# Summing the last destination strip of each pooling from gathered rows, with three table groups in the first pooling

### What does this kernel compute?

```python
# network 0, two layers: pooled over src
pooled = segment_sum(h[dst], src) / deg
# network 1, four layers
agg = segment_sum(h[src], dst) / maximum(deg, 1)
h = relu(h @ Ws + agg @ Wn + b)
# network 2: messages, summed over dst
messages = concatenate([nodes[src], edge_attr], -1) @ W_message.T
aggregated = segment_sum(messages, dst)
# network 3, two layers (with self loops)
h = elu(segment_sum(ew[:, None] * (h @ W)[s], d) + b)
```

### What does the change do?

Strips 0 to 5 of each pooling over destinations stay dense (`DENSE = 6`). The seventh strip's table pieces and its 196 matmuls are gone. In their place each of its seven blocks of 128 destinations takes a list of up to 18 x 128 edges, read once from the sorted edge list. The source rows of a list (both float16 parts, 512 bytes) are gathered from HBM by indirect DMAs of 128 rows, six to a group, two group buffers; VectorE builds 0/1 matrices (128 edges x 128 destinations) from the edges' destinations, and TensorE multiplies them. 21 such groups are put between the dense pieces of strips 1 to 5. For that the feature rows of every layer are also stored to HBM (`hrows`). Table pieces go through five buffers instead of seven. One function, `layer_chain`, takes the place of `sage_layers`, `conv_layers` and, for the message step, `pool_neighbours`. The first stage finds where each block's list starts, and also sends the kernel down its overflow path if a list is too long. In `pool_with_features` the table groups have three buffers, and the space for it comes from single buffers elsewhere.

```diff
+GT = 18
+GU = 3
+GH = GT // GU
+NGH = GU * US
...
+        if lists:
+            @block.gpsimd
+            def _(pool):
+                for n in range(US):
+                    nc.gpsimd.indirect_dma_start(out=k.glist[:, n, :], out_offset=None, in_=flat,
+                                                 in_offset=bass.IndirectOffsetOnAxis(k.gof[:, n:n + 1], 1),
+                                                 bounds_check=last, oob_is_err=False).then_inc(got.h, 16)
...
 NBUF = 7
+RING = 5
...
+def store_rows(k, sp, rows, parity, b0, b1):
+    sp.dma_start(k.hrows[parity][b0 * P:b1 * P, :].rearrange("(b p) f -> p b f", p=P),
+                 rows[:, b0:b1, :, :].rearrange("p b a f -> p b (a f)")).then_inc(k.sem("hr_out").h, 16)
...
+AHEAD = 3
...
                 for g in range(1, NSG):
-                    if g >= 2:
-                        sp.wait_ge(used.h, used.at(g - 1))
-                        sp.sem_inc(turn.h, 1)
-                    load_turned(k, sp, tbuf, g, g % 2, width(g))
+                    if g >= AHEAD:
+                        sp.wait_ge(used.h, used.at(g - AHEAD + 1))
+                    load_turned(k, sp, tbuf, g, g % AHEAD, width(g))
...
+DENSE = NU - 1
+GATHER_AT = {at: n for n, at in enumerate(sorted([(s, i) for s in range(1, DENSE) for i in (1, 4, 7, 10)] + [(4, 13)]))}
...
+def layer_chain(k, kind, v, dst, layers, at_scale, tbuf, factor=None, out=None):
...
+            @block.gpsimd
+            def _(pool):
...
+                for l in range(L):
+                    pool.wait_ge(hr_out.h, hr_out.at(16 * (len(ROW_STORES) + l * NU)))
+                    for i in range(NGH):
+                        n = l * NGH + i
+                        if n >= 2:
+                            pool.wait_ge(g_used.h, g_used.at(n - 1))
+                        for t in range(GH):
+                            at = 2 * (i % GU * GH + t)
+                            g.indirect_dma_start(out=grow[:, n % 2, t, :], out_offset=None, in_=k.hrows[l % 2],
+                                                 in_offset=bass.IndirectOffsetOnAxis(k.glist[:, i // GU, at:at + 1], 0),
+                                                 bounds_check=bound, oob_is_err=False).then_inc(g_got[n % 2].h, 16)
...
+                def gathered(l, i):
+                    n, b = l * NGH + i, i // GU
...
+                    pe.wait_ge(hot_ok.h, hot_ok.at(n + 1))
+                    pe.wait_ge(g_got[n % 2].h, g_got[n % 2].at(16 * GH * (n // 2 + 1)))
+                    for t in range(GH):
+                        for part in range(2):
+                            mm = T.matmul(to, grow[:, n % 2, t, part * P:(part + 1) * P], hot[:, n % 2, t, :],
+                                          start=(not conv and i % GU == 0 and t == 0 and part == 0),
+                                          stop=(i % GU == GU - 1 and t == GH - 1 and part == 1), skip_group_check=True)
+                    mm.then_inc(g_used.h, 1)
...
+                for l in range(L):
+                    for s in range(DENSE):
+                        for i in range(NH):
...
+                            dense_piece(l, s, i)
...
+                            if (s, i) in GATHER_AT:
+                                h = GATHER_AT[s, i]
+                                gathered(l, h)
...
+                def hots(l, i):
+                    n = l * NGH + i
+                    if n >= 2:
+                        dve.wait_ge(g_used.h, g_used.at(n - 1))
+                    V.tensor_tensor(hot[:, n % 2, :, :], k.iota[:, 0:P].unsqueeze(1).to_broadcast([P, GH, P]),
+                                    k.gdl[:, i // GU, i % GU * GH:(i % GU + 1) * GH].unsqueeze(2).to_broadcast([P, GH, P]),
+                                    ALU.is_equal).then_inc(hot_ok.h, 1)
```

More of the change, by code:

```diff
@@ L598, in build_tables @@
         n_spill = sb("n_spill", [1, 1], I32)
+        blocks = sb("blocks_g", [P, 12], F32)
+        lane = sb("lane_g", [P, 1], F32)
+        excess = sb("excess_g", [P, US], F32)
         degl = sb("degl", [P, NS], F32)
@@ L1137, in turned_view, with turned_done @@
         "p (b j l t) -> p b j l t", b=4, l=P, t=2)[:, 0:n]
-def turned_done(k):
-    for h in range(2):
+def turned_done(k, groups=2):
+    for h in range(groups):
         for b in range(4):
-            k.sem(f"table_in{h * 4 + b}").base += 16 * len([g for g in range(h, NSG, 2) if b < width(g)])
+            k.sem(f"table_in{h * 4 + b}").base += 16 * len([g for g in range(h, NSG, groups) if b < width(g)])
 def split_and_pool(k, v, at, dst, factor, weight=None, own=None, load_factor=True, layer=None, keep=False):
@@ L1175, in _ @@
             if over_src:
-                for i in range(NBUF):
+                for i in range(k.ring):
                     load_piece(k, sp, tbuf, 0, i)
@@ L1179, in _ @@
                 sp.dma_start(k.h_kept, v[:, :]).then_inc(k.sem("v_kept").h, 16)
+            for a, b in ROW_STORES if store else ():
+                sp.wait_ge(lo_ok.h, lo_ok.at(b))
+                store_rows(k, sp, k.hs, 0, 4 * a, min(4 * b, NS))
         @block.vector
@@ L1927 @@
 HALVES = [(0, 4), (4, US)]
[L1930 to L1974, removed]
@@ L1977, in next_rows @@
[L1977 to L1987, removed]
@@ L1990, in rows_part @@
[L1990 to L2006, removed]
@@ L2009, in rows_low @@
[L2009 to L2018, removed]
+DENSE = NU - 1
+LAST_S = NU - 1
+CHUNKS = [(0, 0), (0, 1), (1, 0), (1, 1), (2, 0), (2, 1), (LAST_S, 0), (3, 0), (3, 1), (4, 0), (4, 1), (LAST_S, 1),
+          (5, 0), (5, 1)]
@@ new lines, with chunk_of, chunk_width, blocks_of @@
+TURNS = [0, 1, 2, 3, 4, LAST_S, 5]
+TURN_AT, TURN_LAST_AT, OWN_AT = 2, 12, 12
+GATHER_AT = {at: n for n, at in enumerate(sorted([(s, i) for s in range(1, DENSE) for i in (1, 4, 7, 10)] + [(4, 13)]))}
+def chunk_of(s, q):
+    if s < DENSE:
+        return slice(s * STRIP + q * HALF, s * STRIP + (q + 1) * HALF)
+    return slice((s * US + HALVES[q][0]) * P, (s * US + HALVES[q][1]) * P)
+def chunk_width(s, q):
+    return HALF if s < DENSE else (HALVES[q][1] - HALVES[q][0]) * P
+def blocks_of(s, q):
+    return [s * US + i for i in range(*HALVES[q])]
@@ L2026, in sage_layers @@
     z_full, z_hi, z_lo = k.sem("z_full"), k.sem("z_hi"), k.sem("z_lo")
-    acc = [k.bank[h] for h in range(2)]
-    with table_buffer(k, True) as tbuf, nc.sbuf_tensor(f"hs{k.next()}", [P, NS, 2, P], F16) as hs2:
-        rows = [k.hs, hs2]
-        split_rows(k, v, True, at_scale, layers[0][1], None, tbuf, False)
+    o_T, o_copied, o_out = k.sem("o_T"), k.sem("o_copied"), k.sem("o_out")
+    hr_out, g_set, g_used, hot_ok, gdl_ok = (k.sem(n) for n in ("hr_out", "g_set", "g_used", "hot_ok", "gdl_ok"))
@@ new lines, in layer_chain, with count, before, acc @@
+    g_got = [k.sem(f"g_got{b}", fresh=True) for b in range(2)]
+    turned = {(l, s): l * NU + j for l in range(L) for j, s in enumerate(TURNS)}
+    def count(l, s, q):
+        return l * len(CHUNKS) + CHUNKS.index((s, q)) + 1
+    def before(l, s, q):
+        same = [(m, c[0]) for m in range(L) for c in CHUNKS if c[1] == q]
+        i = same.index((l, s))
+        return None if i == 0 else count(*same[i - 1], q)
+    def acc(s, q):
+        return k.bank[q if s < DENSE else 6 + q][:, 0:chunk_width(s, q)]
@@ new lines, in scale, with turn_bank, events, sb @@
+    def scale(part, l):
+        return k.scales[:, part, at_scale + l:at_scale + l + 1]
+    def turn_bank(q, n):
+        return k.bank[4 + q][:, 0:n * P]
+    def events(l, s):
+        first = (l, s - 1) if s else (l - 1, DENSE - 1)
+        return ([first] if first[0] >= 0 else []) + ([(l, LAST_S)] if s == DENSE - 1 else [])
+    with ExitStack() as own_space:
+        def sb(name, shape, dt):
+            return own_space.enter_context(nc.sbuf_tensor(f"{name}{k.next()}", shape, dt))
+        rows = [k.hs] + ([sb("hs", [P, NS, 2, P], F16)] if L > 1 else [])
+        grow = sb("grow", [P, 2, GH, 2 * P], F16)
+        hot = k.edge_loc[:, :, :, :].rearrange("p c i t -> p (c i t)")[:, 0:2 * GH * P].bitcast(F16).rearrange(
+            "p (b t c) -> p b t c", b=2, c=P)
+        own = [k.own_scaled] + ([sb("own", [P, D], F32)] if conv else [])
+        out_rows = dst[:, :].rearrange("p (b f) -> p b f", f=D)
@@ L2033, in _ @@
             def _(sp):
-                load_strips(k, sp, tbuf, steps)
+                stores = {}
+                for l in range(L - 1):
+                    for j, s in enumerate(TURNS):
+                        piece = (l * DENSE + DENSE - 1) * NH + TURN_LAST_AT if s == LAST_S else (
+                            l * DENSE + s + 1) * NH + TURN_AT
+                        stores[piece + R + 2] = (l, s)
+                for n in range(R, total):
+                    sp.wait_ge(used.h, used.at(n - R + 1))
+                    load_piece(k, sp, tbuf, n // NH % DENSE, n % NH, n % R)
+                    if n in stores:
+                        l, s = stores[n]
+                        sp.wait_ge(z_lo.h, z_lo.at(2 * turned[l, s] + 2))
```

(199 more changed lines are left out.)

308 lines of the change are left out of this document (131 added, 177 removed).

### What does the profiler show before the change?

One profiled execution on the slowest core, in us unless ns is written; L12 is line 12 of the kernel. 1 busy time (PEld: TensorE's weight loads), 2 busy tenths in 40 slices (PEclk: granted clock), 3 DMA queues, 4 the chain that ended last, 5 costly groups with the idle time before them and its releaser, 6 DMA issues. The chain is left out here.

```text
span 3442.0 us, 42796 instructions
## 1 busy us (share of the span) xinstructions
PE 3108.4 (90%) x18237; PEld 1780.0 (52%) x18237; DVE 902.6 (26%) x1697; ACT 733.4 (21%) x1172; POOL 158.3 (5%) x119
## 2 busy tenths in 40 slices
PE   1799789995999689999999999997999768999998
PEld 1688644552444245555555555553555664555554
DVE  6999712223100430100001010004100562111111
ACT  4799611114000410000000000001000472000000
POOL 5000033330000000000000000000000000000000
PEclk6899889997999899999999999999999878999999
DMA  7244699973566045555555555551655102555554
GB/s 245 76 132 132 164 192 155 176 129 79 134 152 143 0 137 140 137 143 142 141 141 141 140 138 144 148 146 47 174 151 152 36 38 79 141 141 142 144 141 134
DMA packets 740822, 453.39 MB, mean 132 GB/s; under 512 B 349204, under 2 KB 736302, under 8 KB 740048
## 3 DMA queue, kind: packets, MB, share of 16 engines
q1 hardware_dynamic: 706290, 412.62, 48.3%
q10 hardware_dynamic: 32702, 31.44, 3.0%
q0 software_dynamic: 1664, 6.92, 0.6%
HBM read 316.30 MB, written 54.34 MB: 108 GB/s over the span
## 5 line engine op out<-in xcount | busy, mean ns | idle before, releaser
L1967 PE MATMUL acc<-tbuf,hs 128*128 128x448 fp8e4 x8232 | 1573.6, 353 | 1.9 <-PEq L1172 1.9
L1967 PEld LDWEIGHTS acc<-tbuf,hs 128*128 128x128 f16 x8232 | 805.7, 98 | 765.0 <-issue 30.1
L1545 PE MATMUL acc<-tbuf,hs 128*128 128x512 fp8e4 (+1 forms) x1300 | 285.7, 373 | 21.7 <-DMA tbuf<-table 21.7
L703 PE MATMUL quad<-K,S 128*128 128x196 bf16 x1568 | 277.0, 249 | 16.0 <-DVE K L643 11.8
L683 ACT ACTIVATE stage<-quad 128x784 fp8e4<-128x784 f32 x392 | 289.4, 828 | 8.8 <-PE quad L703 5.3
L707 PE MATMUL deg<-K,S 128*128 128x196 bf16 x1568 | 275.8, 247 | 0.0
L1427 PE MATMUL acc<-tbuf,hs 128*128 128x512 fp8e4 (+1 forms) x1300 | 266.4, 368 | 0.7 <-issue 0.7
L1275 PE MATMUL acc<-tbuf,hs 128*128 128x448 fp8e4 x1372 | 259.7, 352 | 2.9 <-DVEq L1310 2.9
L2094 DVE SCALAR_TENSOR_TENSOR B<-acc,scales,C 128x448 f32<-128x448 f32 x56 | 38.1, 681 | 805.3 <-PE acc L1967 805.3
L2073 ACT ACTIVATE H<-B,vectors 128x448 f32<-128x448 f32 x56 | 37.4, 668 | 876.6 <-DVE B L2098 876.6
L1275 PEld LDWEIGHTS acc<-tbuf,hs 128*128 128x128 f16 x1372 | 133.7, 98 | 128.7 <-issue 4.6
(11 more groups left out here) (282 smaller groups left out, 1899.4 us busy)
## 6 DMA issues: line engine op xcount, KB each, us to landing
tbuf<-table SPq DMA_DIRECT2D x343, 448.0 KB, 3.5
tbuf<-table SPq DMA_DIRECT2D x343, 336.0 KB, 3.1
table<-stage SPq DMA_DIRECT2D x6, 5488.0 KB, 19.5
feat<-in_edge_attr_dram ACTq DMA_DIRECT2D x27, 448.0 KB, 5.6
C<-factors ACTq DMA_DIRECT2D x2, 3136.0 KB, 11.8
table<-stage SPq DMA_DIRECT2D x2, 2744.0 KB, 12.2
A<-x_kept ACTq DMA_DIRECT2D x1, 3136.0 KB, 10.3
C<-factors SPq DMA_DIRECT2D x1, 3136.0 KB, 11.1
```

Source lines behind the costliest of these rows:

```text
L703: mm = T.matmul(pair[quad % 3][:, at:at + NKEY], S[:, q, i, :], K[:, q, i, :], start=(w % 2 == 0), stop=True, skip_group_check=True)
L1545: mm = T.matmul(acc[g % 2][:, 0:n * P], k.hs[:, j, part, :], counts[:, :, j // 2, :, j % 2], start=(j == 0 and part == 0), stop=(j == NL - ...
L1967: mm = nc.tensor.matmul(acc[h][:, 0:HALF], rows[:, g * US + r, part, :], counts[:, (r - lo) * STRIP + h * HALF:(r - lo) * STRIP + (h + 1) ...
```

### What were the times without the change?

| what | us |
|---|---|
| median of three runs (lowest, highest) | 3454.41 (3440.25, 3460.5) |
| the profiled execution, its own time | 3444.14 |
| its span | 3442.0 |
| TensorE busy | 3108.4 (90%) |
| VectorE busy | 902.6 (26%) |
| ScalarE busy | 733.4 (21%) |
| GpSimd busy | 158.3 (5%) |

### What did the forecast say?

TensorE was taken to bound all seven poolings over destinations. 161 saved - 14 handovers - 4 finding lists + 10 first pooling = 153 us, giving 3,301 us, range 3,270 to 3,365; faster 0.93.

### What happened to the run time?

The kernel now needs 4.1% less time.

The changed kernel takes 3307.38 us (median; 3296.43 to 3309.09) against 3449.36 us before: ratio 0.9585, 95% interval 0.9565 to 0.9605. The forecast was 3,301 us. The profiled execution has a span of 3294.9 us, 147.1 us less than the 3442.0 us before. It is the fastest of four (3296.43 us); the other three took 3306.51 to 3309.09 us, and no trace shows where their extra 10 us lie.

What follows compares the result with a forecast made beforehand.

Steps and rivals of the forecast that it cites:

- the poolings: Seven poolings over destinations: each loses 37.5 us of dense matmuls, gets 14.5 us of narrow ones; 161 us saved in all.
- handovers: TensorE in the seven poolings: 21 switches a pooling at an estimated 0.1 us, 14 us lost in all.
- the third table group: First pooling: three table groups return 10 us, at most the 21.7 us that it waits for the table.
- the steps that find the lists: Small steps finding the edge lists: a guessed cost of 4 us.
- The pace of the narrow products: TensorE's 252 added 128-column matmuls a pooling: 57.5 ns each, 14.5 us.
- The gathers keep up: GpSimd beside the poolings: 126 x 1.3 = 164 us of issue against some 240 us of pooling, so off the path.
- The rival: Gathers cost about 2.3 us each, 290 us of issue outlast 262 us; kernel about 3,650 us; slower given 0.05.
- The row stores: Storing feature rows to HBM was claimed to fit beside TensorE, at no cost in time.
- The bound of 21.7 us: First pooling's wait for the table, taken as the most that three table groups could return.

### Why was the prediction right, and what it mis-sized?

**The main cause.** In each of seven poolings, 196 products of 448 columns gave way to 252 of 128 columns on the engine that sets the time. At 189 and 55.8 ns that is 37.0 us less and 14.1 us more; seven times, 161 us, of which 131.0 arrived. With ten of the twelve products of each gathered group left out as well, the kernel took 3239.1 us instead of 3307.4, 68 of the 82 us that their pace gives, and the two GCN poolings lost 24.1 us where the pace gives 23.4: TensorE's products are what the time is made of.

**The total came that close partly by luck.** It was forecast to 6 us (3,301 against 3307.38). But the poolings were forecast to gain 147 us after their handovers and gained 131.0 in the trace, while the third table group gave 17.3 instead of 10 us and the steps that find the lists cost less than their 4. The gain was forecast at 153 us; it measured 142.0 between the medians and 147.1 between the traced spans.

**The pace of the narrow products was right.** The forecast took 57.5 ns from the narrow last group of the first pooling; the trace after shows 55.8 ns for products that each load their own weights. The Trainium skill, "TensorE: Matmul & The Clock Gate", section "Back-to-back issue gap", gives some 81 ns for a steady stream of such pairs at 128 columns and about 56 ns for the isolated gap. The trace disagrees with the first figure and agrees with the second; by the first, an estimate, the gathered products of a pooling would have taken 252 x 81 ns = 20.4 us, and seven poolings would have gained about 44 us less.

**The gathers keep up, as forecast.** The rival was that gathers cost more than the 1.3 us seen before and outlast the dense work. There are 882 of them; most take 1.00 + 0.30 us, and GpSimd waits for TensorE to free buffers for 395 us in all; no idle time stands ahead of the gathered products. With five of six gathers left out, the stages in the trace shrink by 3.3 us in all and the median by 13 us (3294.3 us), which is not clear of noise: the gathers are nearly free.

**Mis-sized: the handovers.** The forecast set 0.1 us at each of 21 handovers of a pooling, from dense products to a group of twelve gathered ones and back, 14 us in all. The trace shows no gap there: twelve products take 0.67 us from the first one's start to the start of the next dense product. Almost the same, 13.6 us, were lost elsewhere, in one wait of 1.8 to 2.1 us per pooling: VectorE builds a 0/1 matrix that has to wait for the group behind the fifth strip before it reads the sum bank that TensorE needs. With the bank read first, both waits of the GCN stage went and it took 525.6 instead of 529.5 us; the kernel as a whole was not faster for it (3312.9 us), as other gaps came in. The total of this term was right by luck, its mechanism wrong.

**Missed: the start of the message step's pooling.** The row stores were counted as fitting beside TensorE. In the message step they were issued inside the block that has to end before the pooling starts, 13.65 us of issuing on SyncE, and TensorE waited 10.45 us there instead of 2.9. It also came back slower: the granted clock was 0.56 in the idle stretch and 0.58 in the first 5.4 us behind it, then 1.00, that is, 1.2 GHz for most of it and then 2.4; before the change it was 1.00 at this place. The Trainium skill, "TensorE: Matmul & The Clock Gate", section "Part 1: The HAM clock gate (the "warmup" mystery)", has these two levels, the lower one after idling; the trace agrees. With these stores issued from ScalarE's queue the wait was 2.17 us and the kernel took 3295.4 us, 13 us less than the changed kernel on the same chip (3308.4 us).

**Mis-sized: the third table group.** Forecast 10 us of at most 21.7; it gave 17.3. The wait for the table fell by 12.8 us (21.7 to 8.9), and TensorE's busy time in the first pooling fell by 4.9 us (325.9 to 321.0). Some 4 us of the latter are clock: two of the waits that went (7.1 and 2.9 us) had been followed by 5.0 and 3.1 us at a granted clock of 0.50, and the trace after is at 1.00 there. The bound of 21.7 us was not one: 8.8 of it stood ahead of the pooling's first product and stayed (8.9), and the clock that came back was not in it. With two table groups in place of three again, the first pooling ended at 784.4 us again, as before the change. DMA digits of 9 did not mean that the loads could not be brought forward.

**Mis-sized: finding the lists.** Of the 4 us allowed, at most 1.6 show: the first pooling starts 0.4 us later, and 1.2 us were lost between it and the SAGE poolings.

The sum in the traces: 161 - 13.6 (the seven waits) - 11.4 (message step: 7.6 of wait, and 3.8 of products at the lower clock, 2.2 of them behind that wait and 1.6 behind its wait ahead of the sixth strip) - 2.9 (one wait for a table piece at the start of the SAGE stage, whose cause no run tested) leaves 133.1, measured 131.0; with 17.3 and -1.2 that is the 147.1 us by which the span fell.

### What carries over to other kernels?

Where TensorE sets the time, count the columns it streams: a sparse part done by gathered rows and narrow 0/1 products pays when its columns are fewer (here 252 x 128 against 196 x 448) and the issue of a group's gathers stays under TensorE's time from one group to the next, here 6 x 1.30 = 7.8 us against some 9 (from 1426.81 to 1435.80 us in the trace after). Then look at each in-order queue: work that waits for a later event must not stand ahead of work that someone needs now (VectorE's matrix ahead of the bank), and a DMA issue inside a block delays whatever follows the block. A transfer called "off the path" is so only if its issuing is, too.

### What did the runs show that was not expected?

A gather issued while VectorE builds a 0/1 matrix takes some 1.60 us instead of 1.00. In the trace after, the matrix at 1446.60 us ends at 1447.56, and the gather issued at 1446.84 ends at 1448.44, 0.88 us later. So it goes in that trace for 107 of the 882 gathers, which end 0.87 or 0.88 us behind the matrix; gathers with VectorE idle took 0.99 to 1.02 us. The Trainium skill, "SBUF — State Buffer", section "🔬 SBUF: two separate sides", describes a port pair that GpSimd and some VectorE instructions lock in turn, so that GpSimd cannot write descriptors meanwhile. The trace agrees with that, as these gathers end a fixed time behind the matrix; no run here shows that it is this lock.

With six gathers a group, some executions show short gaps ahead of products, even inside a group of twelve where nothing is waited for. The timeline of TensorE in a run in which only the order of VectorE's work was changed:

```profile
1986.23 0.61 PE L2158 MATMUL acc<-edge_loc,grow 128*128 128x128 f16 x8
1987.88 0.22 PE L2158 MATMUL acc<-edge_loc,grow 128*128 128x128 f16 x1 [1.04 <-issue]
1988.58 0.34 PE L2158 MATMUL acc<-edge_loc,grow 128*128 128x128 f16 x3 [0.49 <-issue]
```

With the products at the lower clock behind some of them, they made the stage of the four SAGE poolings and that of the message step up to 17 and 14 us longer than in the first trace after. They were nearly absent with one gather of six on the same chip. Their cause stays open.
